# One input moved between VectorE and GpSimd, and whole scans for twelve of sixteen units in passes that carry a state

## What was changed

The input of pair 3 goes from VectorE to GpSimd and that of pair 7 from GpSimd to VectorE; VectorE now makes those of pairs 6 and 7 one after the other behind scan 7. In odd passes the units of pairs 2 to 7 are scanned in one, as in even passes. Their second half starts from the seam's zero decay, so the carried state is put into its input's first column: ScalarE computes the decay of that first step for all 16 states, GpSimd multiplies it with the last states of the pass before ("carry"), and adds the product to the first column of each pair's input ("edge"). The first half takes its initial value from the state. The fences move from the last three units to units 1 to 3.

```diff
@@ -1092,7 +1098,7 @@
 VECTOR_LAST = (6, 7)
 
 
-POOL_MADE = (2, 4, 5, 7)
+POOL_MADE = (2, 3, 4, 5)
 VECTOR_MADE = tuple(p for p in range(PAIRS) if p not in POOL_MADE)
 
 
@@ -1105,18 +1111,20 @@
     ("conv", 0), ("conv", 1), ("gate", 0), ("rank", 0), ("sums", 2), ("sums", 3), ("dt", 0), ("sums", 4), ("sums", 5),
     ("sums", 6), ("sums", 7), ("sums", 8), ("sums", 9), ("sums", 10), ("sums", 11), ("sums", 12), ("sums", 13))
 SCALAR_ORDER = (
-    ("decay", 0), ("decay", 1), ("keep", 0), ("decay", 2), ("decay", 3), ("decay", 4), ("add", 0), ("root", 0),
+    ("decay", 0), ("decay", 1), ("first", 0), ("keep", 0), ("decay", 2), ("decay", 3), ("decay", 4), ("add", 0), ("root", 0),
     ("decay", 5), ("norm", 0), ("turn", 0), ("decay", 6), ("decay", 7), ("decay", 8), ("decay", 9), ("decay", 10),
     ("x", 0), ("z", 0), ("tables", 0), ("decay", 11), ("rank", 0), ("decay", 12), ("decay", 13), ("mag", 0),
     ("decay", 14), ("relu", 0), ("over", 0), ("decay", 15), ("small", 0), ("square", 0), ("under", 0), ("big", 0),
     ("log", 0))
 VECTOR_ORDER = (
-    ("input", 0), ("scan", 0), ("scan", 1), ("join", 0), ("input", 1), ("input", 3), ("scan", 2), ("stats", 0),
-    ("scan", 3), ("root", 0), ("scan", 4), ("scan", 5), ("input", 6), ("scan", 6), ("scan", 7), ("scan", 8), ("scan", 9), ("scan", 10), ("scan", 11), ("scan", 12), ("scan", 13), ("scan", 14), ("scan", 15),
-    ("soft", 0), ("soft", 1), ("soft", 2), ("soft", 3), ("u", 0))
+    ("input", 0), ("scan", 0), ("scan", 1), ("join", 0), ("input", 1), ("scan", 2), ("stats", 0), ("scan", 3), ("root", 0),
+    ("scan", 4), ("scan", 5), ("scan", 6), ("scan", 7), ("input", 6), ("input", 7), ("scan", 8), ("scan", 9), ("scan", 10),
+    ("scan", 11), ("scan", 12), ("scan", 13), ("scan", 14), ("scan", 15), ("soft", 0), ("soft", 1), ("soft", 2), ("soft", 3),
+    ("u", 0))
 POOL_ORDER = (
-    ("input", 2), ("read", 0), ("input", 4), ("input", 5), ("read", 1), ("read", 2), ("read", 3), ("read", 4),
-    ("input", 7), ("read", 5), ("read", 6), ("read", 7))
+    ("carry", 0), ("input", 2), ("edge", 2), ("input", 3), ("edge", 3), ("read", 0), ("input", 4), ("edge", 4), ("input", 5),
+    ("edge", 5), ("read", 1), ("read", 2), ("edge", 6), ("edge", 7), ("read", 3), ("read", 4), ("read", 5), ("read", 6),
+    ("read", 7))
 
 
 class Early:
@@ -1341,6 +1349,8 @@
         self.inp, self.u_kept = sb("inp", [P, INPUTS, RUN]), sb("u_kept", [P, 2, NCH, CH])
         self.turns, self.small = chip.bank[:, TURNS:TURNS + 2, :].rearrange("p k (c t) -> p k c t", c=NCH), \
             chip.bank[:, WIDE, :].rearrange("p (c t) -> p c t", c=NCH)
+        self.first_step, self.first = sb("first_step", [P, 1]), sb("first", [P, DS])
+        self.carry = sb("carry", [P, JOINED, PAIR])
         self.read = sb("read", [P, READS, PAIR, NCH, CH])
 
 
@@ -1358,9 +1368,9 @@
     return m.turns[:, (k + 1) % 2]
 
 
-def lanes(run):
-
-    return run.rearrange("p (n c t) -> p n c t", n=PAIR, c=NCH)
+def lanes(run, n=PAIR):
+
+    return run.rearrange("p (n c t) -> p n c t", n=n, c=NCH)
 
 
 def over_channels(rep, p):
@@ -1370,6 +1380,11 @@
 def made_by(k, p):
 
     return tuple(k * len(own) + sum(n <= p for n in own) for own in (VECTOR_MADE, POOL_MADE))
+
+
+def joined(k, p):
+
+    return k % CHUNKS == 0 or p >= JOINED_FROM
 
 
 def own_last(k, p):
@@ -1416,7 +1431,7 @@
         names = ("one", "stats", "moments", "log", "rough", "newton", "rooted", "shift", "normed", "turned", "h", "conv", "gate", "x_silu",
                  "z_silu", "ranked", "rank_out", "bc_out", "dt_raw", "dt_out", "abs", "over", "small", "squared", "under", "big", "logged", "soft", "dt", "u")
         self.f = {n: chip.sem("mf_" + n) for n in names}
-        names = ("written", "kept", "decay", "input_v", "input_g", "half", "state", "read", "read_v", "summed", "gated", "projected",
+        names = ("written", "kept", "decay", "input_v", "input_g", "half", "step", "first", "carry", "edge", "state", "read", "read_v", "summed", "gated", "projected",
                  "added")
         self.s = {n: chip.sem("mc_" + n) for n in names}
         self.b_here, self.c_here = ([chip.sem("mc_%s_here%d" % (n, g)) for g in range(GROUPS)] for n in "bc")
@@ -1554,6 +1569,14 @@
             if k >= 2:
                 a.wait_ge(s["input_g"], (k - 1) * len(POOL_MADE))
             a.activation(m.u_kept[:, k % 2], u_of(m, k), ACT.Copy).then_inc(s["kept"], 1)
+        if what == "first" and k % CHUNKS:
+            a.wait_ge(self.f["u"], k + 1)
+            if k >= CHUNKS:
+                a.wait_ge(s["carry"], k // CHUNKS)
+            c = NCH - 1
+            a.activation(m.first_step[:], step_of(m, k)[:, c, 0:1], ACT.Copy).then_inc(s["step"], 1)
+            a.wait_ge(s["step"], k // CHUNKS + 1)
+            a.activation(m.first[:], m.w.a[:, k // CHUNKS, c], ACT.Exp, scale=m.first_step[:]).then_inc(s["first"], 1)
         if what == "decay":
             self.decay(a, k, n)
 
@@ -1566,7 +1589,7 @@
             a.wait_ge(s["state"], at - DECAYS + 1)
         for c in range(NCH):
 
-            first = 1 if c > 0 and k % CHUNKS == 0 else 0
+            first = 1 if c > 0 and joined(k, n // PAIR) else 0
             last = a.activation(self.half(DECAY + at % DECAYS, c)[:, first:], step_of(m, k)[:, c, first:], ACT.Exp,
                                 scale=m.w.a[:, k // CHUNKS, c, n:n + 1])
         last.then_inc(s["decay"], 1)
@@ -1607,13 +1630,17 @@
         else:
             v.wait_ge(s["input_v"], by_vector)
         v.wait_ge(s["decay"], at + 1)
-        if k % CHUNKS == 0:
+        if k % CHUNKS and p >= JOINED_FROM:
+            v.wait_ge(s["edge"], k // CHUNKS * JOINED + p - JOINED_FROM + 1)
+        if joined(k, p):
 
             run = slice(n % PAIR * NCH * CH, (n % PAIR + 1) * NCH * CH)
+            before = m.state[:, p, run.start + CH - 1:run.start + CH] if k % CHUNKS else 0.0
             v.tensor_tensor_scan(m.state[:, p, run], self.chip.bank[:, DECAY + at % DECAYS, :],
-                                 m.inp[:, (k * PAIRS + p) % INPUTS, run], 0.0, ALU.mult, ALU.add).then_inc(s["state"], 1)
+                                 m.inp[:, (k * PAIRS + p) % INPUTS, run], before, ALU.mult, ALU.add).then_inc(s["state"], 1)
             return
-        fence = n >= UNITS - DECAYS and k < PASSES - 1
+        split = PAIR * JOINED_FROM
+        fence = n >= split - DECAYS
         for c in (1, 0):
             lane = (n % PAIR * NCH + c) * CH
             run = slice(lane, lane + CH)
@@ -1624,7 +1651,7 @@
             if fence and c == 1:
                 last.then_inc(s["half"], 1)
         if fence:
-            v.wait_ge(s["half"], k // CHUNKS * DECAYS + n - (UNITS - DECAYS) + 1)
+            v.wait_ge(s["half"], k // CHUNKS * DECAYS + n - (split - DECAYS) + 1)
             last = self.fence(v, at)
         last.then_inc(s["state"], 1)
 
@@ -1638,8 +1665,35 @@
         if what == "input":
             g.wait_ge(s["kept"], k + 1)
             self.make_input(g, k, p, m.u_kept[:, k % 2]).then_inc(s["input_g"], 1)
+        if k % CHUNKS and what == "carry":
+            self.carry_over(g, k)
+        if k % CHUNKS and what == "edge":
+            self.add_carry(g, k, p)
         if what == "read" and not own_last(k, p):
             self.read_out(g, k, p).then_inc(s["read"], 1)
+
+    def carry_over(self, g, k):
+
+        m, s = self.m, self.s
+        last = lanes(m.state[:, JOINED_FROM:, :].rearrange("p q r -> p (q r)"), JOINED * PAIR)[:, :, NCH - 1, CH - 1]
+        g.wait_ge(s["first"], k // CHUNKS + 1)
+        g.wait_ge(s["state"], k * UNITS)
+        if k >= CHUNKS:
+            g.wait_ge(s["edge"], k // CHUNKS * JOINED)
+        g.tensor_tensor(m.carry[:].rearrange("p q n -> p (q n)"), m.first[:, PAIR * JOINED_FROM:], last, ALU.mult)\
+            .then_inc(s["carry"], 1)
+
+    def add_carry(self, g, k, p):
+
+        m, s = self.m, self.s
+        edge = lanes(m.inp[:, (k * PAIRS + p) % INPUTS])[:, :, NCH - 1, 0]
+        by_vector, by_pool = made_by(k, p)
+        g.wait_ge(s["carry"], k // CHUNKS + 1)
+        if p in POOL_MADE:
+            g.wait_ge(s["input_g"], by_pool)
+        else:
+            g.wait_ge(s["input_v"], by_vector)
+        g.tensor_tensor(edge, edge, m.carry[:, p - JOINED_FROM], ALU.add).then_inc(s["edge"], 1)
 
     def read_out(self, eng, k, p):
 
```

More of the change, by code:

```diff
@@ L1085 @@
 READS = 6
+JOINED_FROM = 2
+JOINED = PAIRS - JOINED_FROM
 SUM, TURNS, DECAY, WIDE, NARROW = 0, 1, 3, 6, 7
```

## The program it belongs to

```
dt = softplus(x_dbl[..., :DT_RANK] @ dtp_w + dtp_b)
A = -exp(A_log)
def step(hstate, inp):
    dt_i, B_i, C_i, x_i = inp
    dA = exp(dt_i[..., None] * A)
    hstate = dA * hstate + (dt_i * x_i)[..., None] * B_i[:, None, :]
    y = einsum('bdn,bn->bd', hstate, C_i)
    return (hstate, y)
```

## Baseline

| | before |
|---|---|
| time, median of 3 runs | 608.73 us (608.65 to 609.8) |
| profiled execution, its own time | 609.98 us |
| its span on the slowest core | 608.2 us (cores 598.1 to 608.2) |
| VectorE busy | 472.3 us (78%) |
| TensorE matmuls busy | 372.5 us (61%) |
| ScalarE busy | 302.0 us (50%) |
| GpSimd busy | 275.6 us (45%) |
| GpSimd idle until the kept copy of u | 47.4 us in 8 passes, the longest 24.2 us |
| a small GpSimd operation (memset, 1 x 256) | 304 ns |
| scans of a half (L1622) | 128, 729 ns each |
| scans of both halves in one (L1613) | 64, 1207 ns each |

### One profiled run, no edit

One profiled execution on the slowest core, in us unless ns is written; L12 is line 12 of the kernel. 1 busy time (PEld: TensorE's weight loads), 2 busy tenths in 40 slices (PEclk: granted clock), 3 DMA queues, 4 the chain that ended last, 5 costly groups with the idle time before them and its releaser, 6 DMA issues. The chain is left out here.

```text
span 608.2 us, 6835 instructions; the slowest of 8 cores (598.1 to 608.2 us)
## 1 busy us (share of the span) xinstructions
PE 372.5 (61%) x1568; PEld 216.0 (36%) x1568; DVE 472.3 (78%) x1235; ACT 302.0 (50%) x679; POOL 275.6 (45%) x166
## 2 busy tenths in 40 slices
PE   7399795795976078786868877787957220000323
PEld 3166453374444043543435443435433120000111
DVE  5489797287581778989798989989797669998565
ACT  1488784243235668586957687686853220000021
POOL 3402700610140197987979697879796200001000
PEclk9689799598796579789987899898978755555555
DMA  4893000000000615234250908072330000000000
GB/s 109 221 265 101 3 2 2 0 1 1 0 1 1 207 72 171 108 98 182 71 209 3 276 1 277 2 174 105 126 153 1 1 9 2 9 8 5 0 1 9
DMA packets 24589, 45.42 MB, mean 75 GB/s; under 512 B 8039, under 2 KB 14308, under 8 KB 24420
## 3 DMA queue, kind: packets, MB, share of 16 engines
q1 hardware_dynamic: 22724, 43.84, 23.1%
q10 hardware_dynamic: 1824, 1.14, 0.9%
HBM read 42.49 MB, written 0.39 MB: 71 GB/s over the span
## 5 line engine op out<-in xcount | busy, mean ns | idle before, releaser
L1652 POOL TENSOR_TENSOR m_read<-m_state,m_c_rep 128x1024 f32<-128x1024 f32 x62 | 145.0, 2352 | 11.5 <-DVE bank L1633 4.7
L1537 PE MATMUL bank<-m_read,ident 128*128 128x512 f32 x256 | 127.0, 645 | 25.1 <-POOL m_read L1652 25.1
L1570 ACT ACTIVATE bank<-bank,w_a 128x256 f32<-128x256 f32 (+1 forms) x256 | 101.5, 455 | 31.6 <-DVE bank L1872 13.5
L1595 POOL TENSOR_TENSOR m_inp<-m_u_kept,m_b_rep 128x1024 f32<-128x1024 f32 x32 | 75.0, 2346 | 52.3 <-ACT m_u_kept L1556 47.4
L1622 DVE TENSOR_TENSOR_SCAN m_state<-bank,m_state,m_inp 128x256 f32<-128x256 f32 x128 | 85.1, 729 | 8.8 <-ACT bank L1570 7.7
L1613 DVE TENSOR_TENSOR_SCAN m_state<-bank,m_inp 128x512 f32<-128x512 f32 x64 | 74.6, 1207 | 16.1 <-ACT bank L1570 15.8
L1537 PEld LDWEIGHTS bank<-m_read,ident 128*128 128x128 f32 x256 | 51.9, 207 | 84.9 <-issue 51.4
L568 ACT ACTIVATE s_prob<-bank,s_shift 128x512 f32<-128x512 f32 x64 | 43.9, 689 | 13.2 <-DVE s_shift L490 10.4
L483 DVE TENSOR_REDUCE s_top<-bank 128x1 f32<-128x512 f32 x64 | 43.8, 685 | 6.1 <-PE bank L431 6.1
L2253 PE MATMUL bank<-db_follow,db_below 77*77 77x512 f16 x2 | 1.3, 636 | 72.1 <-DVE db_follow L2196 70.1
L1595 DVE TENSOR_TENSOR m_inp<-bank,m_b_rep 128x1024 f32<-128x1024 f32 x32 | 38.3, 1218 | 1.5 <-DMA m_b_rep<-m_rows 0.2
(11 more groups left out here) (440 smaller groups left out, 756.8 us busy)
## 6 DMA issues: line engine op xcount, KB each, us to landing
m_b_rep<-m_rows SPq DMA_DIRECT2D x32, 512.0 KB, 7.8
m_c_rep<-m_rows SPq DMA_DIRECT2D x32, 512.0 KB, 10.3
w_taps<-in_mb_conv SPq DMA_DIRECT2D x1, 2048.0 KB
w_in_w<-in_mb_in SPq DMA_DIRECT2D x1, 1024.0 KB
s_k<-kparts SPq DMA_DIRECT2D x6, 128.0 KB, 2.6
w_out_w<-in_mb_out SPq DMA_DIRECT2D x1, 512.0 KB
s_q<-qparts SPq DMA_DIRECT2D x3, 128.0 KB, 2.4
s_q<-qparts ACTq DMA_DIRECT2D x3, 128.0 KB, 3.8
```

The costliest lines, as they stand in the source:

```text
L1537: done = pe.matmul(self.chip.bank[:, SUM, :], self.chip.ident[:], m.read[:, q % READS, n % PAIR].rearrange("p c t -> p (c t)"), start=(n = ...
L1570: last = a.activation(self.half(DECAY + at % DECAYS, c)[:, first:], step_of(m, k)[:, c, first:], ACT.Exp, scale=m.w.a[:, k // CHUNKS, c, n ...
L1595: return eng.tensor_tensor(lanes(m.inp[:, q % INPUTS]), u.unsqueeze(1).broadcast_to([P, PAIR, NCH, CH]), over_channels(m.b_rep, p), ALU.mult)
L1652: return eng.tensor_tensor(m.read[:, q % READS], lanes(m.state[:, p]), over_channels(m.c_rep, p), ALU.mult)
```

## On the chip

The edit cost 2.6% of the run time.

| | before | changed |
|---|---|---|
| time, median | 609.26 us (608.65 to 610.32) | 626.42 us (624.46 to 638.45) |
| ratio to before | | 1.0263 (95%: 1.0242 to 1.0284), slower |
| profiled execution, span of the slowest core | 608.2 us | 622.4 us |
| joined passes, mean | 32.64 us | 34.60 us |
| carried passes with a front, mean | 33.91 us | 36.55 us |

What follows compares the result with a forecast made beforehand. Three chains across engines, no engine alone, were taken to set a scan-stage pass. Gains of 5.7 us (three carried passes), 1.3 (last) and 1.6 (four joined) sum to 8.6 us, giving 600.2 us, range 595 to 606.5.

Steps and rivals of the forecast that it cites:

- The bound: Scan stage: no engine alone sets a pass; VectorE's scans, ScalarE's decays 10 and 11, SiLU and logarithm form the chain.
- Statistics, root and the transposed input come 0.9 us sooner, to about 10.6 us into the pass: Front of the next pass: input 3 (1.2 us) leaves VectorE's stretch ahead of the statistics, so these come 0.9 us sooner.
- GpSimd's idle time of 3.3 us a pass as room: GpSimd: seven small operations at 0.3 us, 2.1 us a carried pass, fit in its idle time for the kept copy.
- The gate held by the last VectorE input: TensorE's gate matmuls wait until 15.6 us into the pass, end near 17; SiLU and second table load end near 18.9.
- The gain of whole scans: Carried passes: whole scans of 1.21 us replace half pairs of 1.39, saving some 2 us of VectorE; pass gains 1.9 us.
- The 0.4 us a joined pass: Joined passes: decay 11, at 19.46 us before, comes 0.4 us sooner; four such passes give 1.6 us.
- The last pass: Last pass, on VectorE alone: a gain of 1.3 us, net of the late GpSimd edges.
- The way to slower: Gate held by input 7 drops TensorE's clock, delays SiLU; small GpSimd operations cost 1 us each: 611 us; slower, chance 0.07.

## Afterwards

### Why the kernel became slower and the prediction was wrong

The main cause of the 2.6% is the place of one GpSimd operation. Making the input of pair 3 ahead of the read of pair 0 (the multiplication of its states by C) delays that read by 2.1 us in joined passes, which start from zero, and by 2.6 us in carried ones. TensorE's fixed order has the first two sums, which need the read, ahead of the transposes of the next front; ScalarE's fixed order has the copy of the transposes ahead of decay 6 and on; VectorE's scans wait for those. With the read alone put back ahead of that input, everything else of the change kept, the kernel took 608.77 us instead of 626.42 (ratios to the kernel before 0.9969 and 1.0263), and ScalarE's wait for the transposes went from 29.7 to 14.2 us.

The same as means over the eight cores and the three joined and three carried passes behind the first, in us behind the start of VectorE's multiplication that makes u (dt times x, the factor in every input). Decay 10 and decay 11 are ScalarE's exp(dt*A) for units 10 and 11; the table loads and both SiLU stand between them:

| | joined: before | changed | read put back | carried: before | changed | read put back |
|---|---|---|---|---|---|---|
| GpSimd's read of pair 0 ends | 7.7 | 9.9 | 7.8 | 7.6 | 10.9 | 8.3 |
| norm ends | 11.8 | 11.0 | 10.9 | 12.4 | 11.8 | 11.7 |
| transposes begin | 12.1 | 14.2 | 12.4 | 12.5 | 15.8 | 12.4 |
| first two sums and direct term take | 3.5 | 4.5 | 4.6 | 3.9 | 5.1 | 3.9 |
| from decay 10's end to decay 11's start | 4.0 | 4.5 | 4.5 | 4.0 | 5.0 | 4.7 |

TensorE's clock has a part in it: in one joined pass of the changed kernel the sums and the direct term ran at a granted 0.50 (1.2 GHz) and took 5.5 us, against 3.4 us at 0.82 before. On average they took 0.9 us longer in joined and 1.2 us in carried passes. In joined passes that excess stayed when the read was put back, so there it comes with the rest of the change and not with the read's place; in carried passes it went.

Point by point:

- **The bound.** That scans, decay 10, SiLU, decay 11 and the logarithm form the chain of a pass held. But the prediction gave no link from GpSimd's read through TensorE's sums to the transposes.
- **"Statistics, root and the transposed input come 0.9 us sooner, to about 10.6 us into the pass": the step that failed.** The norm did end 0.8 us sooner in joined passes and 0.6 in carried ones, so the half of the step that is VectorE's held. The transposes, forecast 0.9 us sooner, began 2.2 and 3.3 us later. The prediction took the way from norm to transposes as free; it had mostly been, because the sums of pair 0 ended before the norm did. With the read put back, ScalarE's copy of the transposes ended 10.6 us behind the first scan in the carried passes whose sums ran at full clock: the forecast number, in a kernel that leaves out the late read.
- **GpSimd's idle time of 3.3 us a pass as room.** The added operations did fit (0.19 us an edge, 0.22 the carry, against 0.3 estimated). The sum of its work was the wrong question: its order decides when the read that others wait for is done. The hint was in the timeline before: TensorE began the first two sums as soon as that read ended (at 348.55 us the sums, at 348.49 the read), and the transposes stand behind them. TensorE's 25.1 us of waiting for reads on the page before were no such hint, as only 1.9 us of them lay there.
- **The gate held by the last VectorE input.** The prediction let the gate matmuls wait for it and still had SiLU and the second table load end near 18.9 us. They did wait, 13.0 us in seven passes, and the same 13.0 us with the read put back, so this is no part of the 17.7 us between those two kernels. But it was not free: ScalarE waited some 4.2 us for the gate ahead of SiLU of z, in both, and decay 11 began 0.6 to 0.8 us later behind decay 10 with the read put back than before. By these rows a free gate would have given some 4.5 us in seven passes. Decay 11, forecast at 18.9 us behind the first scan, began at 20.0 in joined and 20.4 in carried passes. With the gate freed by reading u's kept copy that wait was gone, and carried passes took 35.53 us instead of 36.55; but that edit slowed VectorE's last two inputs from 2.33 to 6.16 us in the pass looked at, joined passes grew from 34.60 to 35.37, and the kernel took 627.29 us.
- **The gain of whole scans.** 1.9 us a carried pass was forecast. With the read put back carried passes gained 1.0 us (33.91 to 32.87), joined ones lost 0.2 instead of gaining 0.4, and the last gained nothing (33.38 to 33.56) instead of 1.3: 8.6 us forecast, 2.2 us by these means (0.3% of the time). A whole scan with a carried state takes 1.267 us, not 1.21. By the busy times of the two pages (85.1 us for 64 units scanned by halves before, 58.6 us for 48 whole ones after) a unit saved 0.11 us of VectorE, 1.3 us a carried pass and not 2. In joined passes the slower sums used up what the earlier norm gave, and the held gate cost the rest. The 0.4 us a joined pass does not follow from its own rows either: 18.9 against 19.46 is 0.6. With the whole scans alone, inputs as before, the kernel took 610.81 us, 0.3% slower than before.
- **The last pass.** A gain of 1.3 us was forecast. VectorE did finish its scans 1.3 us sooner into it (mean over cores), and its own two reads then took longer, beside a read on GpSimd. VectorE in the last pass of the changed kernel, where before the same two took 2.33 us:

```profile
479.18 4.40 DVE L1706 TENSOR_TENSOR m_read<-m_state,m_c_rep 128x1024 f32<-128x1024 f32 x2
```

- **The way to slower.** The prediction's strongest rival named the gate and small GpSimd operations of 1 us each, at 611 us. The small operations took 0.2 us; the gate cost what is said above and is not the main cause; and the loss was 17 us, not 2.
- **How sure each part is.** Shown: the read's place carries the loss. Supported: that it acts through TensorE's order, as moving the sums behind the step-size matmul, with the read as late as in the changed kernel, brought 615 us (what that move does to the kernel before was not tried); moving them only behind the convolution brought 619.77 us, since they then held the gate. The moved inputs alone on the kernel before gave 620.39 us, 10.6 us over it; the changed kernel's other 6 us show in the carried passes, 1.2 us each, where the carry, two edges and ScalarE's small operations also stand ahead of the late read, and in the last pass, 1.7 us. Worked out from rows only: this share, the gate's price and the clock's part; no run held the clock fixed.

### What to carry to other kernels

When an operation is moved in an engine's fixed order, look at what now comes later on that engine and follow its consumers through their fixed orders, before adding up busy time or idle room: a delay of one GpSimd operation reached three other engines here. A queue item that others wait for should stand ahead of one that can come later: made behind the read, the input of pair 3 was still ready some 5 us before its scan. And a matmul group with slack fills a gap for TensorE: pushing the sums back on TensorE (615 us) did not recover what putting the read back on GpSimd did (609 us), and the convolution then took 6.52 us in one pass instead of 3.72.

### What the runs showed of the hardware

- VectorE's multiplication of 128 x 1024 fp32 values took 1.19 to 1.23 us with one input in PSUM, whatever GpSimd did. With both in SBUF it took 1.20 us beside an idle GpSimd and up to 3.37 us beside GpSimd's multiplications, one of which then took 3.34 us instead of 2.35. The page "SBUF — State Buffer" of the Trainium skill says, under "Who interferes with whom", that a VectorE instruction with two SBUF inputs contends with a GpSimd instruction that reads SBUF. The traces agree.
- The same four sums of 512 columns took 1.98 us at a granted clock of 1.00 and 3.78 us at 0.50, in neighbouring passes of one kernel, with gaps ahead of them of 1.27 and 0.63 us: the last gap alone does not tell the clock.
